# Ternary weights through one buffer slot instead of two, and half of an input load moved to another queue

### What does this kernel compute?

```python
x = L0_attn_x                                    # (4, 4096, 1024) f32
x = x + attn(layernorm(x), w_lin)
x = x + ffn(layernorm(x), weight, alpha, bias)

def attn(x, w_lin):                              # H=16 heads, K=31, R=64
    w = softmax(einsum('btc,fc->btf', x, w_lin).reshape(B, T, H, K))
    # we[t, s] = w[t, s - t + 30] where 0 <= s - t + 30 < 31, else 0
    return einsum('bhts,bhsr->bhtr', we, x_heads)

def ffn(input, weight, alpha, bias):
    delta = 0.7 * mean(abs(weight))
    w_ternary = where(weight > delta, 1.0, where(weight < -delta, -1.0, 0.0))
    return einsum('bsd,od->bso', input, w_ternary * alpha) + bias
```

### Which lines change?

The two sign results now always go to the first slot of each half of `wet`, and ScalarE waits for add q-1 ahead of each pair of signs after the first. The load of tiles 8 to 15 is cut in two: tiles 8 to 11 stay on ScalarE's queue, tiles 12 to 15 go to GpSimd's queue behind the loads of `wlTb`, bias and alpha, with a semaphore of their own for which VectorE waits ahead of tile 12.

```diff
@@ gpsimd
         gpsimd.dma_start(alphas[:], alpha_d[:]).then_inc(sems["ldba"], 16)
+        gpsimd.dma_start(
+            bass.AP(xs, 12 * C, [[NT * C, 128], [C, 4], [1, C]]),
+            bass.AP(x_d, 12 * 128 * C, [[C, 128], [128 * C, 4], [1, C]]),
+        ).then_inc(sems["ldxt"], 16)
@@ vector
         for q in range(8):
             vector.wait_ge(sems["tch"], q + 1)
-            o_ = (q % 2) * C
-            vector.tensor_tensor(wtern[:, q * C:(q + 1) * C], wet[:, o_:o_ + C],
-                                 wet[:, WET_ROWS_PAD + o_:WET_ROWS_PAD + o_ + C],
-                                 ALU.add).then_inc(sems["tern"], 1)
+            vector.tensor_tensor(wtern[:, q * C:(q + 1) * C], wet[:, 0:C],
+                                 wet[:, WET_ROWS_PAD:WET_ROWS_PAD + C], ALU.add).then_inc(sems["tern"], 1)
 
         vector.wait_ge(sems["ldx2"], 16)
         for i in range(8, NT):
+            if i == 12:
+                vector.wait_ge(sems["ldxt"], 16)
             stats_tile(vector, xs[:, i * C:i * C + 512], xs[:, i * C + 512:(i + 1) * C], 1 + i, 128)
@@ scalar
         scalar.dma_start(
-            bass.AP(xs, 8 * C, [[NT * C, 128], [C, 8], [1, C]]),
-            bass.AP(x_d, 8 * 128 * C, [[C, 128], [128 * C, 8], [1, C]]),
+            bass.AP(xs, 8 * C, [[NT * C, 128], [C, 4], [1, C]]),
+            bass.AP(x_d, 8 * 128 * C, [[C, 128], [128 * C, 4], [1, C]]),
         ).then_inc(sems["ldx2"], 16)
@@ scalar
         for q in range(8):
-            if q > 1:
-                scalar.wait_ge(sems["tern"], q - 1)
-            o_ = (q % 2) * C
-            scalar.sign(wet[:, o_:o_ + C], wTf[:, q * C:(q + 1) * C], bias=cstb[:, 4:5])
-            scalar.sign(wet[:, WET_ROWS_PAD + o_:WET_ROWS_PAD + o_ + C], wTf[:, q * C:(q + 1) * C],
+            if q > 0:
+                scalar.wait_ge(sems["tern"], q)
+            scalar.sign(wet[:, 0:C], wTf[:, q * C:(q + 1) * C], bias=cstb[:, 4:5])
+            scalar.sign(wet[:, WET_ROWS_PAD:WET_ROWS_PAD + C], wTf[:, q * C:(q + 1) * C],
                         bias=cstb[:, 0:1]).then_inc(sems["tch"], 1)
```

More of the change, by code:

```diff
@@ L235, in _ @@
         gpsimd.dma_start(alphas[:], alpha_d[:]).then_inc(sems["ldba"], 16)
-        finals = [("ldx2", 16), ("ldh", 16), ("ldw", 16), ("ldwl", 16), ("ldba", 32)]
+        gpsimd.dma_start(
+            bass.AP(xs, 12 * C, [[NT * C, 128], [C, 4], [1, C]]),
+            bass.AP(x_d, 12 * 128 * C, [[C, 128], [128 * C, 4], [1, C]]),
+        ).then_inc(sems["ldxt"], 16)
+        finals = [("ldx2", 16), ("ldxt", 16), ("ldh", 16), ("ldw", 16), ("ldwl", 16), ("ldba", 32)]
         fin = {1: (sems["xn1a"], 17), 2: (sems["wnorm"], 16), 3: (wetbs[1], 16),
```

### What does the profiler show before the change?

How to read it: one execution, slowest core, us unless ns; L and a number is a source line. 1 busy time by engine, 2 the same in 40 slices (tenths; PEclk the granted TensorE clock), 3 DMA queues, 4 the chain that set the end, 5 groups by cost and what they waited for, 6 DMA issues and landing times.

```text
span 407.8 us, 2979 instructions; the slowest of 8 cores (397.1 to 407.8 us)
## 1 busy us (share of the span) xinstructions
PE 159.1 (39%) x940; PEld 92.0 (23%) x940; DVE 132.4 (32%) x250; ACT 70.5 (17%) x78; POOL 5.8 (1%) x8
## 2 busy tenths in 40 slices
PE   0000302500000800250068575086910099899990
PEld 0000000200000300020027575086910033333430
DVE  1263933952000311033011968035650013222321
ACT  0005269232010231032010000000035134000000
POOL 5000000000000000000000000000000000000000
PEclk9999999955555775595568555555555579999996
DMA  7999953004999458744714999999304989997422
GB/s 170 290 266 284 322 175 69 0 21 109 207 251 196 92 128 219 148 94 150 161 28 103 203 175 167 170 172 231 77 0 124 184 182 190 166 223 215 161 103 104
DMA packets 85544, 64.53 MB, mean 158 GB/s; under 512 B 69008, under 2 KB 70032, under 8 KB 85528
## 3 DMA queue, kind: packets, MB, share of 16 engines
q10 hardware_dynamic: 15728, 44.11, 38.9%
q1 hardware_dynamic: 68696, 19.21, 30.2%
q0 software_dynamic: 1104, 1.02, 1.8%
HBM read 23.14 MB, written 25.40 MB: 119 GB/s over the span
## 4 chain that ended last, share of the span: by engine, by line
DMA 32%; SPq 21%; PE 20%; DVE 9%; ACT 6%; issue 3%; DVEq 2%; ACTq 2%; POOLq 1%
SPq L199 10%; SPq L207 9%; DMA wlTb<-wlT 9%; DMA stage<-wpad 7%; DMA xn1d<-xn 6%; PE ps_ff L656 4%; PE ps_ff L658 3%; DMA wet<-stage 3%; PE ps_at L633 3%; PE ps_wp L606 3%; DMA xn1T<-xn1d 3%; DMA out<-outst 3%; PE ps_wp L656 3%; PE ps_wp L658 3%; SPq L221 2%
## 5 line engine op out<-in xcount | busy, mean ns | idle before, releaser
L606 PE MATMUL ps_wp<-wlTb,xn1T 128*128 128x496 bf16 x64 | 21.0, 502 | 126.8 <-DMA xn1T<-xn1d 126.8
L633 PE MATMUL ps_at<-wins,wet 128*64 128x64 bf16 x512 | 50.8, 305 | 30.0 <-DMA wet<-stage 21.0
L633 PEld LDWEIGHTS ps_at<-wins,wet 128*64 128x64 bf16 x512 | 50.2, 216 | 31.0 <-issue 31.0
L346 DVE TENSOR_REDUCE sumc<-wpad 128x16 f32<-128x496 bf16 x16 | 10.7, 668 | 114.2 <-ACT wpad L470 113.9
L606 PEld LDWEIGHTS ps_wp<-wlTb,xn1T 128*128 128x128 bf16 x64 | 7.6, 124 | 139.9 <-issue 137.6
L656 PE MATMUL ps_ff<-wtern,xn2T 128*128 128x512 bf16 x64 | 26.8, 419 | 30.9 <-DMA xn2T<-xn2d 29.3
L356 DVE TENSOR_TENSOR xs<-ps_at,xs 128x1024 f32<-128x1024 f32 x16 | 19.6, 1223 | 28.3 <-PE ps_at L633 28.3
L137 DVE BATCH_NORM_STATS2 statsw<-xs 128x6 f32<-128x512 f32 x32 | 22.0, 687 | 17.1 <-DMA xs<-x 15.7
L658 PE MATMUL ps_ff<-wtern,xn2T 128*128 128x512 bf16 x64 | 26.7, 416 | 0.0
L561 ACT ACTIVATE xn2r<-xs,scn,scr 128x1024 bf16<-128x1024 f32 x16 | 18.5, 1229 | 43.8 <-DVEq L379 25.0
L656 PE MATMUL ps_wp<-wtern,xn2T 128*128 128x512 bf16 x64 | 24.3, 380 | 0.0
(11 more groups left out here) (86 smaller groups left out, 115.6 us busy)
## 6 DMA issues: line engine op xcount, KB each, us to landing
stage<-wpad ACTq DMA_DIRECT2D x16, 512.2 KB, 6.9
wins<-xn1d ACTq DMA_DIRECT2D x16, 512.0 KB, 12.1
out<-outst ACTq DMA_DIRECT2D x8, 1024.0 KB, 4.6
wTf<-wT ACTq DMA_DIRECT2D x1, 4096.0 KB, 39.8
xs<-x ACTq DMA_DIRECT2D x1, 4096.0 KB, 51.3
xn2d<-xn2r ACTq DMA_DIRECT2D x4, 1024.0 KB, 7.6
xn1d<-xn ACTq DMA_DIRECT2D x3, 1024.0 KB, 4.9
xs<-x ACTq DMA_DIRECT2D x2, 1024.0 KB, 12.9
```

The lines of the kernel that those rows point to most:

```text
L606: mm = tensor.matmul(pw[:, 0:F], xn1T[:, cc * T + i * 128:cc * T + (i + 1) * 128], wlTb[:, cc * F:(cc + 1) * F], start=(cc == 0), stop=(cc ...
L633: mm = tensor.matmul(pa[64 * jj:64 * jj + 64, h * R:(h + 1) * R], lhsT, rhs, start=True, stop=True)
```

### How long did it take before?

| | |
|---|---|
| time, median of 2 runs | 410.18 us (410.08 to 410.29) |
| profiled execution, its own time | 409.57 us |
| its span on the slowest core (core 5) | 407.8 us (all cores 397.1 to 407.8) |
| busy: PE, DVE, ACT, POOL | 159.1, 132.4, 70.5, 5.8 us |
| the chain that ended last, largest shares | DMA 32%, SPq 21%, PE 20%, DVE 9%, ACT 6% |

### What did the forecast say?

The prediction took the chain of waits in the first fifth of the span to be bound by ScalarE, running without a gap through the signs. It summed 410.2 + 6.8 for seven waits + 0.2 for disturbance to 417.2 us, range 414.5 to 420.

### What happened to the run time?

The kernel now needs 1.3% more time.

The kernel with the change took 416.4 us (median of 11 runs, 411.65 to 419.33) against 410.75 us (10 runs) measured beside it. The ratio is 1.0129, with a 95% interval of 1.0073 to 1.0185: slower by 5.3 us, between 3.0 and 7.6. In some executions the cores of one die run longer at a lower granted clock, as in the profiled one of the change (medians of the dies 412.9 us at 0.685 and 408.3 us at 0.698): the ratio leaves such executions out, so its 5.3 us is not the difference of the two medians, and of that profile only the stretch up to the first stage write is compared.

The account below looks back on a forecast made before the run.

Parts of the forecast that it names:

- this mechanism: Loop of signs and adds: with one slot ScalarE waits for each add, 0.97 us for each of seven waits, 6.8 us.
- the sum: Loop of signs and adds: 0.97 us for each of seven waits, 6.8 us, all of it on the chain.
- The 0.2 us that the prediction added for disturbance: Whole kernel: 0.2 us for disturbance, added to 410.2 + 6.8 to give 417.2 us.
- The step that everything behind the stretch moves with it: Behind the signs: statistics, normalisation, stage writes, transposes and matmuls are released by this stretch; nothing there absorbs the 6.8 us.
- Two smaller steps about the load: Load of tiles 8 to 15: a tail some 20 us late is not waited for; ScalarE's queue empties sooner, no gain.
- its likeliest case: Whole kernel: time within 2%, chance 0.80; the moved load adds nothing to 417.2 us.
- its way to over 2%: Load ahead of VectorE's wT read: the tail competes with wT, 3 us delay, giving 420 us; slower by over 2%: 0.18.
- the normalised rows' first transposing transfers come earlier: ScalarE's queue empties sooner, so xn1d's first write and transposes come earlier; no gain, as the exponential stands behind the signs.

### Why was the prediction right?

The forecast was 417.2 us against 410.2, 7.0 us or 1.7% slower, in a range of 414.5 to 420; measured were 416.4 us and a change of 5.3 us (3.0 to 7.6), 1.3%.

The main cause is the single slot of the sign results: ScalarE now waits for VectorE's add ahead of each pair of signs, 7.3 us over the loop. The prediction had this mechanism and nearly its size. With the slot change alone the kernel took 2.2% more (8.9 us, 5.2 to 12.6); with the load change alone the ratio was 0.9998 (0.9951 to 1.0045). The prediction built the cost from rows of the kernel before: the add starts 0.10 us after the sign, takes 0.69, reaches ScalarE about 0.09 later, so a pair starts 0.97 us later, seven times, 6.8 us. (The rows that it gives for the last step, 88.72 + 0.69 to 89.48, make 0.07 and not 0.09; the handing over measured afterwards is 0.10.) The trace after has pairs 3.07 us apart instead of 2.08, seven waits of ScalarE that sum to 6.6 us, and 7.3 us more from the first sign to the first stage write (41.3 against 34.0). The 0.5 us that the sum leaves out: six rounds are 0.99 us longer instead of 0.97, and the last, ahead of the eighth pair, is 1.33 longer (its wait is 1.22 us instead of 0.89). It is this round on all eight cores, with the load moved or not; what makes its wait longer was not tested. The 0.2 us that the prediction added for disturbance had no source, and no run shows it.

The cost is more than the add. Before, a sign started 0.09 us ahead of the end of the one in front; a handover has no such overlap and pays the signal twice, so 0.69 becomes 0.98 (0.69 + 0.10 + 0.10 + 0.09). The Trainium skill, page "Perfetto Trace Analysis", section "Per-instruction lifecycle: what the profiler-reported window actually captures", says that the reported window of a ScalarE or VectorE instruction ends with the acknowledged write and that the semaphore travels after it; the 0.10 us between one engine's end and the other's start agrees.

The step that everything behind the stretch moves with it held as well, in full or nearly so. Twelve more ScalarE operations ahead of the signs moved the first stage write by 14.0 us and the time by 12.3 (10.0 to 14.6). Taking the statistics of tiles 8 to 15 in VectorE's waits moved it 7.7 us the other way, the time by 4.5 us (1.4 to 7.6) and the mean span of the eight cores by the full 7.7.

Two smaller steps about the load were wrong. The prediction counted it as costing nothing in its likeliest case, and kept the competition between the tail (tiles 12 to 15, now on GpSimd's queue) and the transfer of wT for its way to over 2%, at 3 us. The competition does happen: VectorE's first reduction of wTf starts 1.25 us later over the cores with the whole change and 1.4 with the load moved alone, both later than in any profile with the load unmoved (41.54 to 42.22 us against 42.91 and 43.05), and shortly before wT landed about half of the packets were the tail's (on one core, 131 and 138 in 3 us). On the core that the prediction read, VectorE was still busy with wlT for half a microsecond after wT had landed, so there a delay of wT is not paid in full. What was left of it at the head of the chain did not show in the time: with the load moved alone the ratio was 0.9998, with room for 1.8 us. The prediction also had the normalised rows' first transposing transfers come earlier, since ScalarE's queue would empty sooner. They did not: their mean first start is 56.3 us against 56.1. The half left on ScalarE's queue landed after 51.1 us where the whole had taken 51.3, since the other half was moving at the same time; with the tail held back until wT had landed, on another chip, it took 43.6. Neither step changed the outcome.

Of the 8.6 us by which the first stage write came later over the cores with the whole change, 7.3 are the loop, and they lie inside the measured 3.0 to 7.6; the other 1.3 are the late wT. Left open is whether anything behind the stage write gives some of this back. The slot alone, with its stage write 7.2 us later, cost 8.9 us, so such an absorption isn't shown. That the sum of 6.8 came close to the measured 5.3 is in part luck: the loop cost half a microsecond more than the sum, the load delayed the front by 1.3 us that the sum did not have, and the time still rose by no more than 7.6.

### What carries over to other kernels?

The second slot between ScalarE and VectorE was worth, in each round, the consumer's time (0.69 us), plus two handovers (0.10 each), plus the lost overlap of back-to-back instructions (0.09), because ScalarE sets the pace of this loop; all but the handover back can be read from one round of the trace before. It costs the whole kernel that much only where the loop is on the chain. A delay of 14 us put in by hand ahead of the loop tested that: the time rose by 12.3. The load moved to another queue brought no bandwidth here (51.1 us for half of it, 51.3 for the whole), and, queued without a wait, it delayed a transfer that was needed sooner: wT landed 40.7 us after its issue instead of 39.2 (means over the cores).

### What did the runs show of the hardware?

The stretch from the first sign to the first stage write, work of ScalarE, VectorE and semaphores, repeats to the hundredth: its mean over the cores is 33.97 or 33.98 us in all four kernels with two slots and the statistics behind the loop, and 41.29 and 41.31 in the two with one slot, whatever the transfers around it did.

Transfers spread far more: in the kernel before, the first reduction of wTf, which waits for wlT's product and wT, starts between 40.66 and 42.63 us on the eight cores, and the cores end between 397.1 and 407.8 us. A shift of 1.3 us at the front, though plain in the means of the traces, is lost in that.

Two queues with packets waiting shared the DMA engines about packet for packet: in 3 us GpSimd's queue moved 131 packets and ScalarE's 138, where ScalarE's alone had moved 255.
